# Attention and feed-forward block: a new order in the second half, and a last chunk worked by tiles

**Profiler page.** How to read it: one execution, slowest core, us unless ns; L and a number is a source line. 1 busy time by engine, 2 the same in 40 slices (tenths; PEclk the granted TensorE clock), 3 DMA queues, 4 the chain that set the end, 5 groups by cost and what they waited for, 6 DMA issues and landing times.

```text
span 981.3 us, 23146 instructions
## 1 busy us (share of the span) xinstructions
PE 959.0 (98%) x7943; PEld 527.1 (54%) x7943; DVE 814.9 (83%) x1218; ACT 696.8 (71%) x1304; POOL 229.2 (23%) x228
## 2 busy tenths in 40 slices
PE   8999999999999999999999999999999999999995
PEld 6877544444344344344444344443444788888884
DVE  5369899999999999999999999999942666666655
ACT  3333588888888888888888888888788535545552
POOL 4765500000000000000000000000022656666643
PEclk9999999999999999999999999999999999999999
DMA  8895203323043031330332314313302212222001
GB/s 273 238 324 180 108 25 56 59 42 56 24 73 59 25 56 41 44 71 24 56 55 46 56 24 72 56 29 64 81 8 76 82 54 86 85 85 86 21 22 43
DMA packets 47770, 72.82 MB, mean 74 GB/s; under 512 B 9808, under 2 KB 21712, under 8 KB 47696
## 3 DMA queue, kind: packets, MB, share of 16 engines
q1 hardware_dynamic: 43184, 67.15, 29.2%
q10 hardware_dynamic: 4512, 4.59, 1.4%
HBM read 45.49 MB, written 25.69 MB: 73 GB/s over the span
## 4 chain that ended last, share of the span: by engine, by line
PE 91%; DVE 4%; issue 2%; ACT 2%; DMA 1%; POOL 0%; DVEq 0%; POOLq 0%; ACTq 0%
PE ps L623 28%; PE ps L535 27%; PE ps L724 9%; PE ps L488 7%; PE ps L561 6%; PE ps L764 5%; PE ps L568 2%; PE ps L647 2%; PE ps L655 1%; PE ps L499 1%; DVE x L1148 1%; DVE fused L1189 1%; ACT probs L837 1%; PE ps L578 1%; DVE mx L1013 1%
## 5 line engine op out<-in xcount | busy, mean ns | idle before, releaser
L837 ACT ACTIVATE probs<-ps 128x512 f32<-128x512 f32 x1024 | 533.0, 601 | 93.7 <-PE ps L535 89.1
L535 PE MATMUL ps<-q_stack,k_stack 50*128 50x512 f32 x1024 | 373.9, 445 | 1.3 <-ACT probs L837 1.3
L488 PE MATMUL ps<-k_stack,q_stack 48*128 48x512 f32 x1024 | 364.0, 444 | 0.5 <-DVE mx L1013 0.3
L623 PE MATMUL ps<-probs,v_ones 128*32 128x256 f32 x4096 | 327.0, 391 | 0.5 <-ACT probs L837 0.4
L1018 DVE TENSOR_REDUCE mx_half<-ps 128x1 f32<-128x512 f32 x512 | 326.9, 679 | 0.2 <-PE ps L488 0.2
L1013 DVE TENSOR_REDUCE mx<-ps 128x1 f32<-128x1024 f32 x256 | 313.1, 1223 | 12.5 <-PE ps L488 2.6
L535 PEld LDWEIGHTS ps<-q_stack,k_stack 50*128 50x128 f32 x1024 | 169.0, 184 | 205.4 <-ACT probs L837 171.4
L488 PEld LDWEIGHTS ps<-k_stack,q_stack 48*128 48x128 f32 x1024 | 165.4, 184 | 16.2 <-issue 3.9
L623 PEld LDWEIGHTS ps<-probs,v_ones 128*32 128x32 f32 x4096 | 80.7, 108 | 154.8 <-issue 142.8
L1346 POOL CAST mx_parts<-mx 128x16 fp32r<-128x16 f32 x31 | 6.1, 197 | 419.4 <-DVE mx L1026 419.4
L1189 DVE SCALAR_TENSOR_TENSOR fused<-ps,su_sb,silu 128x512 f32<-128x512 f32 x64 | 47.3, 748 | 66.5 <-ACT silu L922 58.2
(11 more groups left out here) (100 smaller groups left out, 861.4 us busy)
## 6 DMA issues: line engine op xcount, KB each, us to landing
k_stack<-k_parts SPq DMA_DIRECT2D x96, 128.0 KB, 4.5
q_stack<-q_parts SPq DMA_DIRECT2D x192, 64.0 KB, 3.8
q_parts<-parts SPq DMA_DIRECT2D x16, 512.0 KB, 4.2
k_parts<-parts SPq DMA_DIRECT2D x16, 512.0 KB, 3.1
x_raw<-x_cols SPq DMA_DIRECT2D x8, 512.0 KB, 6.1
y_raw<-o_sb SPq DMA_DIRECT2D x128, 32.0 KB
y_in<-y_raw SPq DMA_DIRECT2D x16, 256.0 KB
r_in<-row_rinv SPq DMA_DIRECT2D x16, 256.0 KB
```

Source lines behind the costliest of these rows:

```text
L488: ins = nc.tensor.matmul(mscore[r % 2][:, half * NB:(half + 1) * NB], q_stack[p][at, qc, h, qt * P:(qt + 1) * P], k_stack[p][at, h, half * ...
L535: nc.tensor.matmul(score_bank(n), k_stack[p][at, h, kt * P:(kt + 1) * P], q_stack[p][at, qc, h, :], start=True, stop=True).then_inc(score_ ...
L623: ins = nc.tensor.matmul(pv[2 * HD * h:2 * HD * (h + 1), cols], v_ones[p][:, kt, h, :], probs[:, rt % 2, n, cols], start=(kt == 0 and part ...
L837: nc.scalar.activation(probs[:, rt % 2, h, :], score_bank(G * rt + h), ACT.Exp, scale=SCALE)\
```

**Old kernel.**

| what | value |
| --- | --- |
| median of three runs | 982.85 us (980.99 to 983.44) |
| the profiled execution: its own time | 983.19 us |
| its span | 981.3 us |
| TensorE busy in the span | 959.0 us (98%) |
| VectorE busy | 814.9 us (83%) |
| ScalarE busy | 696.8 us (71%) |
| GpSimd busy | 229.2 us (23%) |
| TensorE busy, 860 to 880 us | 20.00 of 20 us |
| TensorE busy, 900 to 920 us | 19.32 of 20 us |
| TensorE busy, 970 to 981 us | 1.68 of 11 us |

**Computes.**

```python
# x: (4, 1024, 256) float32, 16 heads of 16
q, k, v = x @ wq.T, x @ wk.T, x @ wv.T          # q, k: rotary on the first half of each head
att = softmax(q k^T / sqrt(16))
x1 = layernorm(x + (att v) @ wo.T)
gate = silu((x1 @ w_gate) * s_gate)             # int8 weights, 256 -> 1024
up = (x1 @ w_up) * s_up
out = layernorm(x1 + ((gate * up) @ w_down) * s_down)
```

**Patch.** On TensorE the output projection of chunk n+2 moves in front of gate-up tile 3, and it waits for the low part of y only before the first product that uses it. VectorE's `moments1` moves before `fuse` 3, and its add and normalise before `fuse` 4. GpSimd does low part 3 behind the first root, and the product y_n before the second root. ScalarE's order of silu and high parts shifts. The last chunk's down projection gets a PSUM area of its own per tile (tiles 0 and 1 share a bank) and three counts in place of two; its residual and output go to buffers that are free by then, tiles 0 and 1 are normalised on ScalarE, 2 and 3 on VectorE, and the output is stored in three pieces from two queues.

```diff
             def attn_out(m, dst):
-                pe.wait_ge(y_lo_done, m + 1)
+                pe.wait_ge(y_hi_done, m + 1)
...
+                        if t == 0 and n == 2 * KC:
+                            pe.wait_ge(y_lo_done, m + 1)
...
                 if not first:
                     down(n, s, 1)
+                if left > 1:
+                    attn_out(n + 2, attn_ps)
                 if left > 0:
                     gate_up(n + 1, 1 - s, 3)
-                if left > 1:
-                    attn_out(n + 2, attn_ps)
...
+            def down_last(t, part):
+                n, s = CHUNKS - 1, 1
+                passes = ([(f_hi[s], o) for o in range(OT - 1)] + [(f_lo[s], o) for o in range(OT - 2)],
+                          [(f_hi[s], OT - 1), (f_lo[s], OT - 2), (f_lo[s], OT - 1)])
...
+            down_last(0, 0)
+            down_last(2, 0)
...
+            down_last(0, 1)
+            down_last(1, 0)
+            down_last(1, 1).then_inc(last_down, 1)
+            down_last(2, 1).then_inc(last_down, 1)
+            down_last(3, 0)
+            down_last(3, 1).then_inc(last_down, 1)
... # ScalarE
-                    for o in (2, 3, 4):
+                    for o in (2, 3):
                         silu_gate(n + 1, o)
                         fused_high(n + 1, 1 - s, o)
+                    silu_gate(n + 1, 4)
                     silu_gate(n + 1, 5)
+                    fused_high(n + 1, 1 - s, 4)
                     silu_gate(n + 1, 6)
-                    fused_high(n + 1, 1 - s, 5)
                 if left > 1:
                     x1t_high(n + 2, s, attn_ps)
                 if left > 0:
+                    fused_high(n + 1, 1 - s, 5)
                     fused_high(n + 1, 1 - s, 6)
...
-                    for o in (0, 1):
-                        silu_gate(n + 2, o)
-                        fused_high(n + 2, s, o)
+                    silu_gate(n + 2, 0)
+                    fused_high(n + 2, s, 0)
+                    silu_gate(n + 2, 1)
                 if left > 2:
                     y_high(n + 3)
+                if left > 1:
+                    fused_high(n + 2, s, 1)
... # VectorE
                     fuse(n + 1, 2)
-                    fuse(n + 1, 3)
                 if left > 1:
                     moments1(n + 2)
+                if left > 0:
+                    fuse(n + 1, 3)
                 if not first:
                     scale_down(n)
-                if left > 0:
-                    fuse(n + 1, 4)
-                if not first:
                     add_x1(n, s)
                 if left > 1:
                     normalise(n + 2, 0, res1, x1[s], x1_ready)
                 if left > 0:
-                    fuse(n + 1, 5)
-                    fuse(n + 1, 6)
+                    for o in (4, 5, 6):
+                        fuse(n + 1, o)
... # VectorE, last chunk
+            residual(slice(0, 2), 1, 0)
+            moments(CHUNKS, 0, 0, 3, res1, slice(0, 2))
+            residual(slice(2, 3), 2, 1)
...
+            residual(slice(3, 4), 3, 2)
+            moments(CHUNKS + 1, 0, 0, 3, res1, slice(2, 4))
+            dve.wait_ge(rstd_ready[0], CHUNKS + 2)
+            for t in (2, 3):
+                nc.vector.tensor_scalar(out_last[:, t, :], res1[:, t, :], ln_mean[:, 0, t:t + 1],
+                                        rstd[:, 0, t:t + 1], ALU.subtract, ALU.mult).then_inc(last_ready[t - 2], 1)
... # GpSimd
-                    fused_low(n + 1, 1 - s, (1, 2, 3))
+                    fused_low(n + 1, 1 - s, (1, 2))
                 if left > 1:
                     root(n + 2, 0)
                 if left > 0:
-                    fused_low(n + 1, 1 - s, (4, 5, 6, 7))
+                    fused_low(n + 1, 1 - s, (3, 4, 5, 6, 7))
+                if left > 2:
+                    norm_y(n + 3)
                 if not first:
                     root(n, 1)
                 if left > 2:
-                    norm_y(n + 3)
+                    y_low(n + 3)
                 if left > 1:
                     fused_low(n + 2, s, (0,))
-                if left > 2:
-                    y_low(n + 3)
```

More of the change, by code:

```diff
@@ L159, in build_attention_ffn_block @@
         out_bias = sb("out_bias", [P, TPC], fp32)
+        last_bias = sb("last_bias", [P, 2], fp32)
         ps = ctx.enter_context(nc.psum_tensor("ps", [P, 8 * NB], fp32))
@@ L188, in mx_halves @@
             return mx[:, rc % 2, :].rearrange("p (half m) -> p half m", half=HALVES)
+        out_last = y_n[:, :, :].rearrange("p k t -> p (k t)").rearrange("p (t c) -> p t c", c=C)
+        last_ps = [ps[:, at:at + C] for at in (0, C, NB, 2 * NB)]
         down_ps = ps[:, 0:2 * NB]
@@ L248, in build_attention_ffn_block @@
         bias_ready, out_ready, out_stored = sem("bias_ready"), sem("out_ready"), sem("out_stored")
+        last_down, last_res, last_stored = sem("last_down"), sem("last_res"), sem("last_stored")
+        last_ready = [sem(f"last_ready{t}") for t in (2, 3)]
         START = 2
@@ L468, in _ @@
                 load_next(n + 3)
+            sp.wait_ge(last_ready[0], 1)
+            sp.dma_start(out[(CHUNKS - 1) * CH + 2 * P:(CHUNKS - 1) * CH + 3 * P, :], out_last[:, 2, :])\
+              .then_inc(last_stored, 16)
         @block.tensor
@@ L808, in _ @@
                     phase3(2 * i + s, s, 2)
-            for s in range(2):
-                phase3(CHUNKS - 2 + s, s, 1 - s)
+            phase3(CHUNKS - 2, 0, 1)
+            def down_last(t, part):
+                n, s = CHUNKS - 1, 1
+                passes = ([(f_hi[s], o) for o in range(OT - 1)] + [(f_lo[s], o) for o in range(OT - 2)],
+                          [(f_hi[s], OT - 1), (f_lo[s], OT - 2), (f_lo[s], OT - 1)])
+                for m, (f, o) in enumerate(passes[part]):
+                    ins = nc.tensor.matmul(last_ps[t], f[:, o, t * P:(t + 1) * P],
+                                           wd_sb[:, o, :], start=(part == 0 and m == 0),
+                                           stop=(part == 1 and m == len(passes[1]) - 1))
+                return ins
+            n = CHUNKS - 1
+            pe.wait_ge(down_read, START + n)
+            pe.wait_ge(f_hi_done, OT * (n + 1) - 1)
+            for k in range(2):
+                pe.wait_ge(f_lo_done[k], START + OT // 2 * (n + 1) - 1)
+            down_last(0, 0)
+            down_last(2, 0)
+            pe.wait_ge(f_hi_done, OT * (n + 1))
+            for k in range(2):
+                pe.wait_ge(f_lo_done[k], START + OT // 2 * (n + 1))
+            down_last(0, 1)
[4 more added lines that the diff above has]
+            down_last(3, 1).then_inc(last_down, 1)
         @block.scalar
@@ L980, in _ @@
             n = CHUNKS - 1
[L981 to L986, removed]
+            act.wait_ge(bias_ready, n + 1)
+            for t in range(2):
+                nc.scalar.activation(out_last[:, t, :], res1[:, t, :], ACT.Identity, bias=last_bias[:, t:t + 1],
+                                     scale=rstd[:, 0, t:t + 1]).then_inc(out_ready, 1)
+            act.wait_ge(out_ready, START + TPC * n + 2)
+            act.dma_start(out[n * CH:n * CH + 2 * P, :].rearrange("(t p) c -> p t c", p=P), out_last[:, 0:2, :])\
+               .then_inc(last_stored, 16)
+            act.wait_ge(last_ready[1], 1)
+            act.dma_start(out[n * CH + 3 * P:n * CH + 4 * P, :], out_last[:, 3, :]).then_inc(last_stored, 16)
+            act.wait_ge(out_stored, START + 16 * n)
+            act.wait_ge(last_stored, 16 * 3)
         @block.vector
@@ L1245, in _, with residual @@
             n = CHUNKS - 1
[L1246 to L1262, removed]
+            def residual(tiles, count, step):
+                dve.wait_ge(last_down, count)
+                at = (0, C, NB, 2 * NB)[tiles.start]
+                src = ps[:, at:at + (tiles.stop - tiles.start) * C].rearrange("p (t c) -> p t c", c=C)
+                nc.vector.tensor_tensor(res1[:, tiles, :], src,
+                                        sd_sb[:, :].unsqueeze(1).to_broadcast([P, tiles.stop - tiles.start, C]), ALU.mult)\
+                  .then_inc(last_res, 1)
+                dve.wait_ge(last_res, 2 * step + 1)
+                nc.vector.tensor_tensor(res1[:, tiles, :], res1[:, tiles, :], x1[1][:, tiles, :], ALU.add)\
+                  .then_inc(last_res, 1)
+                dve.wait_ge(last_res, 2 * step + 2)
@@ new lines, in _ @@
+            residual(slice(0, 2), 1, 0)
+            moments(CHUNKS, 0, 0, 3, res1, slice(0, 2))
+            residual(slice(2, 3), 2, 1)
+            dve.wait_ge(rstd_ready[0], CHUNKS + 1)
+            nc.vector.scalar_tensor_tensor(out=last_bias[:, :], in0=ln_mean[:, 0, 0:2], scalar=-1.0,
+                                           in1=rstd[:, 0, 0:2], op0=ALU.mult, op1=ALU.mult).then_inc(bias_ready, 1)
+            residual(slice(3, 4), 3, 2)
+            moments(CHUNKS + 1, 0, 0, 3, res1, slice(2, 4))
@@ L1426, in _ @@
             for half in range(2):
-                pool.wait_ge(var_ready[1], CHUNKS + half)
```

(5 more changed lines are left out.)

**Effect.** Run time went up by 1.1%.

The changed kernel took 992.62 us (median of six runs) against 982.92 us before; the ratio of the two is 1.0107, with a 95% interval of 1.0076 to 1.0138. It is slower by about 1%. Some executions of any of these kernels run at a lower mean granted clock and take longer (the kernel before: 980.6 us at 0.997, 992.4 us at 0.984), so a median can be some microseconds off, and distances read within one profile at full clock are the firmer number.

A forecast was written before the change was run, and what follows sets the result against it. TensorE was taken to set the pace in the second half: 982.85 - 3.3 (loop) - 1.8 (tail) = 977.8 us. Between that and 986 us with the hold, the likeliest was put at 978.8 us, range 976.0 to 984.0.

The forecast's parts named there:

- this hold: Second layer norm: y_n on GpSimd might hold off VectorE's small operations, fuse 0 1.2 us late in five chunks, 6 us.
- the normalise tile: VectorE's first normalise tile lasts until GpSimd's f_lo 3 ends: four tiles take 2.23 us, about 1.4 us otherwise.
- the case with the hold: Five chunks: y_n delays VectorE's small operations, costing 6 us, which eats the gain; slower overall was given 0.12.
- y_lo being late: Output projection: low part of y late too, with y_n's hold some half a microsecond more per chunk, giving 986 us.
- The gain of the loop: Second half, TensorE: 0.4 us for each of six gaps and about 0.9 us in the first chunk, 3.3 us net.
- the first chunk: First chunk of the second half: a 1.6 us gap before the transposes, of which about 0.9 us would be gained.
- The gap in front of the transposes: TensorE's wait before the transposes of x1, 0.7 us in each of six chunks, 1.6 us in the first, closes.
- `fuse` 4, now behind normalise: Up product of tile 6: fuse 4 comes last, to about 935.4, TensorE wants its bank at 935.1, a 0.3 us gap.
- The tail: Last chunk: TensorE ends near 971, VectorE ends about 976.9 instead of 978.7, a gain of 1.8 us.

**Why the prediction was wrong.**

**The main cause.** The kernel became slower because GpSimd's product y_n, 2.40 us long, was moved in front of the second root and is in flight when VectorE computes the small sums of the second layer norm (moments2). One of them, `ln_dev`, takes 0.16 us elsewhere and lasts 2.37 us there, until y_n ends. What stands behind it makes TensorE wait 1.3 us at the up product of tile 2 and 1.1 us for the low part of y (1.6 and 1.3 us from start to start of its products), in each of five chunks. Less the 0.9 us that the change gains in front of the transposes, and with 0.25 us lost at the up product of tile 6, a chunk takes 29.41 us instead of 27.18 us, 11.15 us in all; the new last chunk gives 2.85 us back. Three measurements show it. With GpSimd's two steps exchanged in the kernel before, and nothing else, the kernel took 995.4 us, and a chunk 29.36 us. With one added wait in the changed kernel, so that y_n starts when those sums are done, it took 981.9 us, and a chunk 27.79 us. With y_n cut to 8 columns it took 977.9 us, and a chunk 27.23 us.

**The step that failed** is the one that weighed this hold. The prediction saw it: y_n behind f_lo 7, in the midst of moments2, `fuse` 0 late by 1.2 us for gate-up 2, in five chunks 6 us. But its sum of 977.8 us left this hold at nothing, as a case that might not come, and the forecast of 978.8 us added 1 us for it. The runs showed it in each of the five chunks, with a wait of 1.3 us at gate-up 2. The prediction had already used the same hold as a fact for the normalise tile, where 1.4 us of work took 2.23 us until f_lo ended. And the trace of the kernel before shows it on the very operations in question:

```profile
914.52 1.29 POOL L1387 TENSOR_TENSOR f_lo<-fused,f_hi 128x512 fp32r<-128x512 f32 x1 [0.79 <-ACT f_hi L927]
...
915.12 0.71 DVE L1135 TENSOR_TENSOR ln_mean<-st 128x4 f32<-128x4 f32 x1
...
919.42 0.59 DVE L1155 SCALAR_TENSOR_TENSOR out_bias<-ln_mean,rstd 128x4 f32<-128x4 f32 x1
```

`ln_mean` of moments2, 0.17 us elsewhere, lasts 0.71 us until f_lo 7 ends, and `out_bias`, 0.15 us elsewhere, lasts 0.59 us until y_n ends at 919.99 us. So the case with the hold should have been the forecast: 982.85 - 3.3 - 1.8 + 6 = 983.7 us, no gain. That is a nearer number, and still 9 us too low.

**The second cost of the hold was mis-sized.** The prediction named y_lo being late only as an extreme, "some half a microsecond more per chunk", for 986 us, which is still 6.6 us too low. In fact the wait for y_lo was 1.1 us in each of the five chunks, 5.4 us in all, nearly as much as the one at gate-up 2 (1.3 us each). The way is ScalarE's order: the high part of tile 0 and silu 1 stand in front of y_hi, and both wait behind `fuse` 0. With y_hi alone moved in front of them the kernel took 985.2 us, that wait was gone, and the hold still there.

**The gain of the loop was wrong even without the hold.** The prediction counted 0.4 us for each of six gaps and 0.9 us in the first chunk, 3.3 us. With y_n cut short, and so without the hold, the loop gained 0.8 us. The gap in front of the transposes did close, in all seven places, and `fuse` 4, now behind normalise, did cost the up product of tile 6 a little (about 0.15 us; 0.3 us was forecast), but with y_n cut short a chunk still took 27.23 us, mainly because 0.5 us of waiting for y_lo came in its place, a term that the prediction's sum did not have. The output projection now stands 1.9 us earlier and nothing had made y earlier by as much. At the start, where the first wait of 1.6 us in front of the transposes became one of 1.0 us at an up product, the change gained 0.5 us up to the second transposes, and 1.0 us with y_n cut short; 0.9 + 0.4 = 1.3 us was forecast.

**The tail was right in kind and too small**: 1.8 us were forecast and 2.85 us came. With the new last chunk alone the kernel took 980.0 us. TensorE was put 0.7 us earlier (to 971 us, from 971.7 us) and came out 1.4 us earlier, counted from the start of its last down projection, as its wait of 1.1 us for f_lo there is now filled with products; from VectorE's last operation to the end it took 0.3 us less.

**The place of the output projection**, the change's headline, wasn't the main cost. With the projection put back and all else as changed, the kernel took 991.3 us at a clock of 0.998, a chunk 29.35 us: the wait for y_lo went, the one at gate-up 2 stayed, and one of 1.3 us at the up product of tile 6 came, since f_lo 3 now held VectorE's add (1.95 us instead of 1.23 us). The early place isn't free either: where nothing held `ln_dev`, TensorE still waited 1.1 us per chunk for y_lo with the added wait, and 0.5 us with y_n cut short. No run has the early place, the low part of y in time and no hold all at once, so what the early place can give at best is not shown.

**What is left over.** The two profiled executions differ by 9.2 us, of which 7.7 us lie in the second half and 1.6 us before it, where the granted clock was 0.97 for one stretch. Even so an execution of the changed kernel at a clock of 0.998 took 991.7 us, 8.8 us over the kernel before, so about 1 us of the difference of the medians is not placed.

**What to carry to other kernels.**

```profile
983.63 0.42 DVE L1302 TENSOR_TENSOR res<-res,x 128x256 f32<-128x256 f32 x1
...
983.34 0.70 POOL L1484 TENSOR_TENSOR rstd<-var_eps,neg_half 128x2 f32<-128x2 f32 x1 [4.03 <-DVE var_eps L1191]
```

Why the root does not hold it is not shown.
